# Ring pieces of eight tiles, and the last four ring tiles as x alone

### Which function is being tuned?

```python
# x: (1024, 12500) f32 of zeros and ones, W: (128, 12500) f32
entities = einsum('be,le->bl', x, W)
s = sum(x, axis=1)
s_safe = where(s != 0, s, 1.0)
scale = where(s != 0, 1.0 / s_safe, 1.0)
y = entities * scale[:, None]
```

### What does the change do?

The ring is filled in pieces of 8 tiles. The pieces of the ring now end with tile 87; tiles 88 to 91 come as x alone, one transfer each, and their W is loaded with that of the last five tiles, behind the first piece. ScalarE converts the tiles from 84 on one at a time instead of in pairs. VectorE's sixth check stands ahead of `finish(2)` and `finish(3)`.

```diff
@@ -24,15 +24,17 @@
 SLOTS = 2
 DEEP = SLOTS * UNIT
 RING = 24
-PIECE = 6
+PIECE = 8
 MAIN = 3 * RING
-TAIL = (4, 4, 4, 2, 2, 2, 1, 1)
+TAIL = (4, 4, 4, 2, 2)
 PIECES = (PIECE,) * (MAIN // PIECE) + TAIL
 LOOP = MAIN + sum(TAIL)
-UNITS = LOOP // UNIT
+X_ONLY = DEEP
+UNITS = (LOOP + X_ONLY) // UNIT
 W_LAST_BEHIND = 0
 
 LAST = 5
+W_LAST = X_ONLY + LAST
 FINAL = ((0, 2, 0, LAST),) + tuple((b, b + 1, 0, LAST) for b in range(2, 7)) + ((7, 8, 0, 3), (7, 8, 3, LAST))
 
 CHECKED = tuple((k, k + 1) for k in range(6)) + ((6, 8),)
@@ -51,7 +53,7 @@
 
 def edges(short, B, L):
 
-    shapes = [(short, B + L), (P, LAST * L)]
+    shapes = [(short, B + L), (P, W_LAST * L)]
     shapes += [(P, (b1 - b0) * (j1 - j0) * P) for b0, b1, j0, j1 in FINAL]
     at, table = 0, []
     for rows, cols in shapes:
@@ -64,7 +66,7 @@
     B, L = out.shape
     BANKS = B // P
     ROW = B + L
-    short = E - (LOOP + LAST) * P
+    short = E - (LOOP + W_LAST) * P
     table = edges(short, B, L)
     PART = L + 1
     N = 2 * PART
@@ -83,6 +85,8 @@
         at = FIRST_TILE[k] * P * ROW
         return loop[at:at + PIECES[k] * P * ROW].rearrange("(p j f) -> p j f", p=P, j=PIECES[k])
 
+    x_only = loop[LOOP * P * ROW:LOOP * P * ROW + X_ONLY * P * B].rearrange("(k p f) -> k p f", k=X_ONLY, p=P)
+
     with ExitStack() as ctx:
         def sb(name, shape, dt):
             return ctx.enter_context(nc.sbuf_tensor(name, shape, dt))
@@ -92,7 +96,7 @@
 
         xw = sb("xw", [P, RING, ROW], F32)
         xw_short = sb("xw_short", [P, 1, ROW], F32)
-        w_last = sb("w_last", [P, LAST, L], F32)
+        w_last = sb("w_last", [P, W_LAST, L], F32)
         x_final = sb("x_final", [P, BANKS, LAST, P], F32)
         x_ring = sb("x_ring", [P, DEEP, B], F32R)
         parts = sb("parts", [P, DEEP, N], F32R)
@@ -117,13 +121,13 @@
 
 
 
-        WHOLE = LOOP + LAST
+        WHOLE = LOOP + W_LAST
         room = xw.rearrange("p r f -> p (r f)")
         w_full = tiles(room[:, 0:(WHOLE + 1) * (L + 1)], WHOLE + 1)
         x_full = room[:, (WHOLE + 1) * (L + 1):(WHOLE + 1) * (L + 1) + B]
 
         short_in = sem("short_in")
-        piece_in = [sem(f"piece_in_{k}") for k in range(len(PIECES))]
+        piece_in = [sem(f"piece_in_{k}") for k in range(len(PIECES) + X_ONLY)]
         tiles_in = sem("tiles_in")
         w_last_in = sem("w_last_in")
         final_in = [sem(f"final_in_{k}") for k in range(NF)]
@@ -187,7 +191,7 @@
             nc.gpsimd.memset(one[:, :], 1.0)
             nc.gpsimd.memset(low_max[:, :], 0.0).then_inc(ones_set, 1)
 
-            for k, n in enumerate(PIECES):
+            for k, n in enumerate(PIECES + (1,) * X_ONLY):
                 pool.wait_ge(piece_in[k], 16)
                 pool.sem_inc(tiles_in, n)
             for d, (b0, b1) in enumerate(DONE[:POOL_DONE]):
@@ -208,7 +212,12 @@
                 j = FIRST_TILE[k] % RING
                 sp.dma_start(xw[:, j:j + n, :], piece(k)).then_inc(piece_in[k], 16)
                 if k == W_LAST_BEHIND:
-                    sp.dma_start(w_last[:, :, :], tiles(edge(1), LAST)).then_inc(w_last_in, 16)
+                    sp.dma_start(w_last[:, :, :], tiles(edge(1), W_LAST)).then_inc(w_last_in, 16)
+            for k in range(X_ONLY):
+                old = LOOP + k - RING
+                sp.wait_ge(dve_checked, used(old // UNIT))
+                sp.wait_ge(x_ready, in_ring(old))
+                sp.dma_start(xw[:, (LOOP + k) % RING, 0:B], x_only[k]).then_inc(piece_in[len(PIECES) + k], 16)
             for k, (b0, b1, j0, j1) in enumerate(FINAL):
                 sp.dma_start(x_final[:, b0:b1, j0:j1, :],
                              edge(2 + k).rearrange("p (b j f) -> p b j f", b=b1 - b0, f=P)).then_inc(final_in[k], 16)
@@ -235,20 +244,13 @@
                                      xw[:, bass.ds(DEEP * i % RING + slot(s), UNIT), 0:B],
                                      ACT.Copy).then_inc(x_ready, UNIT)
 
-            def unit_singly(i, s):
-                u = SLOTS * i + s
-                act.wait_ge(products_done, used(u - SLOTS))
-                for j in range(UNIT):
-                    act.wait_ge(tiles_in, UNIT * u + j + 1)
-                    at = (UNIT * u + j) % RING
-                    nc.scalar.activation(x_ring[:, slot(s) + j:slot(s) + j + 1, :], xw[:, at:at + 1, 0:B],
-                                         ACT.Copy).then_inc(x_ready, 1)
-
-            with act.Fori(0, UNITS // SLOTS - 1) as i:
+            with act.Fori(0, LOOP // DEEP - 1) as i:
                 for s in range(SLOTS):
                     unit(i, s)
-            unit(UNITS // SLOTS - 1, 0)
-            unit_singly(UNITS // SLOTS - 1, 1)
+            for t in range(LOOP - DEEP, LOOP + X_ONLY):
+                act.wait_ge(tiles_in, t + 1)
+                act.wait_ge(products_done, used((t - DEEP) // UNIT))
+                nc.scalar.activation(x_ring[:, t % DEEP, :], xw[:, t % RING, 0:B], ACT.Copy).then_inc(x_ready, 1)
 
             for k, b, j0, j1 in CONVERTED:
                 act.wait_ge(final_in[k], 16)
@@ -322,9 +327,9 @@
             low_sum(xw_short[0:short, :, 0:B], 0, 1, rows=short).then_inc(dve_checked, 2)
 
             dve.wait_ge(w_last_in, 16)
-            split(w_last[:, :, :], parts_last[:, :, :], 2).then_inc(parts_last_ready, 1)
-
-            with dve.Fori(0, UNITS // SLOTS) as i:
+            split(w_last[:, X_ONLY:, :], parts_last[:, :, :], 2).then_inc(parts_last_ready, 1)
+
+            with dve.Fori(0, LOOP // DEEP) as i:
                 for s in range(SLOTS):
                     u = SLOTS * i + s
                     at = DEEP * i % RING + slot(s)
@@ -335,6 +340,16 @@
                     dve.wait_ge(dve_checked, used(u - 2))
                     low_sum(xw[:, bass.ds(at, UNIT), 0:B], u + 1, s).then_inc(dve_checked, 1)
 
+            for u in range(LOOP // UNIT, UNITS):
+                dve.wait_ge(products_done, used(u - SLOTS))
+                at = UNIT * u - LOOP
+                split(w_last[:, at:at + UNIT, :], parts[:, slot(u):slot(u) + UNIT, :],
+                      u + 3).then_inc(parts_ready, UNIT)
+                dve.wait_ge(tiles_in, UNIT * u + UNIT)
+                dve.wait_ge(dve_checked, used(u - 2))
+                at = UNIT * u % RING
+                low_sum(xw[:, at:at + UNIT, 0:B], u + 1, u % 2).then_inc(dve_checked, 1)
+
             def check(c):
                 for k in range(*CHECKED[c]):
                     dve.wait_ge(final_in[k], 16)
@@ -382,9 +397,9 @@
             check(4)
             add_pair(1)
             invert(1)
+            check(5)
             finish(2)
             finish(3)
-            check(5)
             finish(4)
             finish(5)
             dve.wait_ge(inverse_done, len(DONE))
@@ -424,7 +439,7 @@
             pe.wait_ge(parts_ready, 1)
             multiply(x_ring[0:short, SHORT_SLOT, :], parts[0:short, SHORT_SLOT, :],
                      first=True).then_inc(products_done, 2)
-            with pe.Fori(0, LOOP // DEEP) as i:
+            with pe.Fori(0, UNITS // SLOTS) as i:
                 for s in range(SLOTS):
                     for j in range(UNIT):
                         t = DEEP * i + slot(s) + j
@@ -491,9 +506,11 @@
     for n in PIECES:
         loop.append(np.concatenate([x_tiles[at:at + n], w_tiles[at:at + n]], axis=2).transpose(1, 0, 2))
         at += n
+    loop += [x_tiles[t] for t in range(LOOP, LOOP + X_ONLY)]
     ends = [np.concatenate([x_t[:short], w_t[:short]], axis=1), side_by_side(w_tiles[LOOP:])]
     for b0, b1, j0, j1 in FINAL:
-        x_end = x_tiles[LOOP + j0:LOOP + j1, :, b0 * P:b1 * P].reshape(j1 - j0, P, b1 - b0, P)
+        first = LOOP + X_ONLY
+        x_end = x_tiles[first + j0:first + j1, :, b0 * P:b1 * P].reshape(j1 - j0, P, b1 - b0, P)
         ends.append(x_end.transpose(1, 2, 0, 3).reshape(P, -1))
     nc = bacc.Bacc("TRN2", target_bir_lowering=False, num_devices=1)
     arrays = {"loop": np.concatenate([part.reshape(-1) for part in loop]),
```

More of the change, by code:

```diff
@@ L277, in _ @@
                 load_w(WHOLE, 1, tiles(edge(0)[:, B:], 1), rows=short)
-                load_w(LOOP, LAST, tiles(edge(1), LAST))
+                load_w(LOOP, W_LAST, tiles(edge(1), W_LAST))
                 for k, n in enumerate(PIECES):
@@ L295, in _ @@
                     t += count * n
+                with act.Fori(0, X_ONLY) as k:
+                    load_x(k + t, x_only.rearrange("k p (b f) -> k p b f", f=P)[k])
+                t += X_ONLY
                 with act.Fori(0, LAST) as j:
```

### What does the profiler show before the change?

One profiled execution on the slowest core, in us unless ns is written; L12 is line 12 of the kernel. 1 busy time (PEld: TensorE's weight loads), 2 busy tenths in 40 slices (PEclk: granted clock), 3 DMA queues, 4 the chain that ended last, 5 costly groups with the idle time before them and its releaser, 6 DMA issues.

```text
span 144.7 us, 2776 instructions
## 1 busy us (share of the span) xinstructions
PE 103.8 (72%) x785; PEld 98.2 (68%) x785; DVE 94.5 (65%) x222; ACT 96.2 (66%) x63; POOL 3.7 (3%) x15
## 2 busy tenths in 40 slices
PE   0310599959679595959779595958869996999980
PEld 0310598849588584849678484859768885988970
DVE  0302978858484957758484956848489795878693
ACT  3203648768484958758484957848489796889971
POOL 1000000000000000000000000000000000000071
PEclk9999999999999999999999999999999999999996
DMA  6989999998989898999999999999999999999913
GB/s 183 413 367 458 443 413 466 390 474 382 482 375 489 375 482 382 474 398 459 405 451 413 443 428 428 436 420 466 390 418 433 438 423 405 423 405 404 384 45 118
DMA packets 4853, 58.16 MB, mean 402 GB/s; under 512 B 542, under 2 KB 1310, under 8 KB 2546
## 3 DMA queue, kind: packets, MB, share of 16 engines
q1 hardware_dynamic: 4706, 57.93, 95.0%
q10 hardware_dynamic: 144, 0.20, 0.4%
HBM read 57.60 MB, written 0.52 MB: 402 GB/s over the span
## 4 chain that ended last, share of the span: by engine, by line
DMA 63%; PE 14%; ACT 8%; DVE 6%; issue 5%; DVEq 1%; SPq 1%; ACTq 0%; POOLq 0%
DMA xw<-loop 54%; PE acc L415 14%; DMA w_last<-ends 8%; ACT x_ring L234 8%; DVE y_sum L347 2%; DVE dve_out L314 1%; DVE parts L307 1%; DVE parts L309 1%; DVE parts_last L307 1%; DVE row_sum L356 0%; DVE row_sum L371 0%; DVEq L307 0%; SPq L202 0%; DVEq L327 0%; ACTq L234 0%
## 5 line engine op out<-in xcount | busy, mean ns | idle before, releaser
L415 PE MATMUL acc<-parts,x_ring 128*128 128x258 f32 (+1 forms) x744 | 98.8, 290 | 36.7 <-ACT x_ring L234 22.7
L415 PEld LDWEIGHTS acc<-parts,x_ring 128*128 128x128 f32 (+1 forms) x744 | 93.3, 193 | 42.0 <-issue 27.5
L234 ACT ACTIVATE x_ring<-xw 128x2048 fp32r (+1 forms) x45 | 84.9, 1912 | 40.7 <-POOLq L192 28.6
L314 DVE SCALAR_TENSOR_TENSOR dve_out<-xw 128x1024 bf16 x46 | 56.1, 1219 | 0.0
L307 DVE CAST parts<-xw 128x256 fp32r x46 | 13.5, 294 | 29.3 <-POOLq L192 21.2
L309 DVE TENSOR_TENSOR parts<-xw,parts 128x256 fp32r<-128x256 f32 x46 | 19.6, 426 | 4.8
L197 POOL TENSOR_SCALAR y<-y_sum,row_sum 128x128 f32<-128x128 f32 x5 | 3.2, 645 | 137.3 <-DVE row_sum L356 137.2
L307 DVE CAST parts_last<-w_last 128x640 fp32r<-128x640 f32 x1 | 0.8, 820 | 7.7 <-DMA w_last<-ends 7.7
L255 ACT ACTIVATE x_last<-x_final 128x640 fp32r<-128x640 f32 (+2 forms) x10 | 5.6, 623 | 0.2
L415 PE MATMUL acc<-parts_last,x_last 128*128 128x258 f32 x40 | 5.0, 282 | 0.0
L415 PEld LDWEIGHTS acc<-parts_last,x_last 128*128 128x128 f32 x40 | 4.9, 189 | 0.0
(11 more groups left out here) (21 smaller groups left out, 4.6 us busy)
## 6 DMA issues: line engine op xcount, KB each, us to landing
xw<-loop SPq DMA_DIRECT2D x12, 3456.0 KB, 26.2
xw<-loop SPq DMA_DIRECT2D x3, 2304.0 KB, 25.9
xw<-loop SPq DMA_DIRECT2D x3, 1152.0 KB, 26.1
x_final<-ends SPq DMA_DIRECT2D x5, 320.0 KB, 23.1
xw<-loop SPq DMA_DIRECT2D x2, 576.0 KB, 24.5
x_final<-ends SPq DMA_DIRECT2D x1, 640.0 KB, 26.2
xw_short<-ends SPq DMA_DIRECT2D x1, 378.0 KB
w_last<-ends SPq DMA_DIRECT2D x1, 320.0 KB, 12.0
```

Source lines behind the costliest of these rows:

```text
L234: nc.scalar.activation(x_ring[:, slot(s):slot(s) + UNIT, :], xw[:, bass.ds(DEEP * i % RING + slot(s), UNIT), 0:B], ACT.Copy).then_inc(x_re ...
L314: return nc.vector.scalar_tensor_tensor(tiles(dve_out[0:rows, buf, 0:n * f // 2], n), low(words[:, :, 0:f // 2]), 0.0, low(words[:, :, f / ...
L415: return nc.tensor.matmul(acc[:, b, 0:N], x, parts, start=first, stop=last)
```

### How long did it take before?

| what | value |
|---|---|
| median time | 146.54 us |
| profiled execution's own time | 146.53 us |
| its span in the profile | 144.7 us |
| PE busy | 103.8 us (72%) |
| DVE busy | 94.5 us (65%) |
| ACT busy | 96.2 us (66%) |
| DMA queue of the loads | 57.93 MB, 95.0% of 16 engines |
| granted TensorE clock | 0.992 |

### Did it help?

New time over old: 1.0065, so slower.

| what | before | after |
|---|---|---|
| median time, 18 runs each | 146.46 us (146.29 to 146.69) | 147.35 us (146.58 to 148.52) |
| ratio after to before, 95% interval | | 1.0065 (1.0042 to 1.0088) |
| profiled execution's own time | 146.53 us | 147.29 us |
| its span in the profile | 144.7 us | 145.5 us |
| granted TensorE clock, mean of the profile | 0.992 | 0.958 |

The median moved by 0.9 us, and the spread grew from 0.4 to 1.9 us. In a second set of 12 runs on another occasion the changed kernel had a median of 146.74 us, ratio 1.0039 (1.0013 to 1.0065), so it is slower in both.

A forecast was written before the change was run, and what follows sets the result against it. Transfers bound the steady part, TensorE the end: 106.8 plus four turns of 4.37, 4.09, 8.1 and 4.96 us gives 141.5 against 140.32, so the end moves by about 1.1 us: 147.6 us, range 146.8 to 148.2.

The forecast's parts named there:

- the pile: Last main piece, tiles 64 to 71: eight tiles unprocessed instead of six, so TensorE has no pause for data from 106.8.
- The landing: Last piece of the main part, ending with tile 71: lands at 104.75 instead of 104.15.
- the W moved ahead: 0.26 MB of W loaded ahead of the last main piece: delays its landing by 0.6 us.
- the same rate for longer rows: Ring transfers: nothing expected from longer rows, since 12 late tiles took 1.38 us each, nearly as pieces of six did.
- The closing stretch: TensorE from 106.8: four turns of 4.37 us, 4.09 for tiles 80 to 83, 8.1 for eight single tiles, 4.96 for final products.
- The tail: Last tiles: eight single ones run without the bubble, 8.1 us; all x lands near 137.5 as before.
- bubbles saved: TensorE's eight single tiles: no bubble of 0.3 us a turn, 0.6 us saved, counted in the sum.
- Moving the sixth check: VectorE's closing chain: putting the check ahead of two finishes leaves the chain as long as it was.

The follow-up runs named there:

- one piece of eight: Changed kernel with pieces of six up to tile 59, one of four, and one of eight for tiles 64 to 71: 149.0 us, ratio 1.0183.

### Why was the prediction right?

**The main cause: eight tiles that land at once near 105 us are more work than the last 40 us have slack for.** Of the whole change, the longer pieces alone cost 0.8 us in one comparison and 1.4 us in the other. The prediction said that the last piece of the main part lands no earlier for being larger, that eight tiles instead of six are then unprocessed, and that TensorE from there on has no pause for data. The runs bear this out. With the piece size alone put back to six, the changed kernel took 145.97 us instead of 147.35 (18 runs) or 146.74 (12 runs, another occasion). With the piece size alone changed to eight, the old kernel took 147.25 instead of 146.46. With only the last piece of eight cut into two of four, the changed kernel took 145.95 us. The wait of ScalarE for data that stood at 120.69 before is back near 121 in both kernels in which the pile is gone (1.51 and 0.33 us long). TensorE's times give the size: with pieces of six, 26 tiles and a wait of 1.27 us took 33.10 us, from 106.65 to the last product; with pieces of eight, 28 tiles without such a wait took 34.13 us, from 107.06 to 141.19. Where the last piece of eight was taken up 0.3 us before the last piece of six (104.33 against 104.59), that leaves 0.7 to 0.8 us.

**The landing: 104.75 forecast, 104.24 and 105.01 measured** in the two profiles of the changed kernel, 104.33 in the one with eight extra products on TensorE (104.15 before). The forecast put it 0.6 us behind the old one for the W moved ahead; two of the three came 0.1 and 0.2 us behind it, and why not 0.6 isn't known. The forecast of the same rate for longer rows held: 10.92 us for eight tiles, 8.21 us for six, both 1.37 us a tile, some 431 GB/s. The Trainium skill, in "DMA: Bandwidth & Descriptors", section Bandwidth, has larger transfers come closer to the peak (341 GB/s at 1 MB, 425 at 16 MB, measured on another issuing path). No gain from it shows here between 3.5 and 4.7 MB a transfer.

**The closing stretch: sized too long by 0.5 us.** The prediction added 4.09 us for tiles 80 to 83 and 8.1 us for the eight single ones, 12.2 us, where 96 products without a break took 11.70. The step that failed is the price of a product: eight products were taken as 1.01 us, as long as a single conversion, where they took 0.96. The busy time of 4.06 us for 32 products gives the same 1.01 us when it is divided (127 ns each), but it holds the full length of the last product once (290 ns in the mean of the profile before). Back to back they come every 0.12 us: (11.70 - 0.29) / 95 = 0.120, and (5.03 - 0.29) / 39 = 0.122 for the last 40. A turn of four tiles that breaks off therefore loses 4.38 - 32 x 0.122 = 0.5 us, not the 0.3 us that the profile lists as idle.

**The tail was said to cancel; it gains 0.5 us.** The prediction set 0.6 us of W moved ahead against 0.6 us of bubbles saved. With pieces of six the new tail takes 145.97 us against 146.46. The first wait that counts came 0.43 us later (121.12 against 120.69), and from that wait to the last product it took 139.75 - 121.12 = 18.6 us instead of 140.32 - 120.69 = 19.6.

**What the prediction left out: the clock.** Its 147.6 us had no term for TensorE's clock. With pieces of eight TensorE idles 2.4 to 2.5 us between pieces, and behind some of these gaps the granted clock falls to 0.50, 1.2 GHz (0.50 from 96.00 to 98.80 in one profile, 0.51 from 107.20 to 110.60 in another), which costs 1.3 to 1.5 us of TensorE's time. The Trainium skill tells of the same kind of thing in "TensorE: Matmul & The Clock Gate", section "HAM oscillation — how this bites in real kernels": products that wait for a DMA after each burst restart throttled, with waits of some 3 to 5 us in its case. The traces agree in kind, but waits of 1.95 to 2.5 us were enough here, and only some of them were followed by a drop. In the steady part this loss is swallowed by the next wait for data. Behind the gap ahead of the last piece nothing swallows it: a profile of a run of 147.94 us has the drop there, and its products up to the last 40 took 30.51 us, against 29.10 in two profiles without it. With eight extra products, which nothing reads, put into that gap, eleven of 12 runs lay between 146.43 and 146.82 us, and one at 148.46; without them, beside it, eight of 12 lay between 146.50 and 146.84. So it is shown what a drop there costs, but not that filling the gap prevents it.

**And a later start of the data.** The run of 147.29 us that was profiled first has no drop in the closing stretch. Its first piece was handed over at 16.25 us instead of 15.47 to 15.57 in the two later profiles, and the last piece of eight, at 105.01 instead of 104.24 to 104.33, was still as late. That is some 0.7 us, about what this run took over one of 146.65 us. What delayed the first piece isn't known.

**The sum, put right.** From the kernel before: -0.5 us for the new tail (145.97 against 146.46) and +0.7 us for the pile (some 146.65 for an undisturbed run, against 145.97; the profiled run of 146.65 us has the eight extra products, and eight of 12 runs without them lie around the same time). The two together would have left the change at +0.2 us, near the bound of no difference. On top come +1.3 to 1.4 us in the runs with a drop in the closing stretch and some 0.65 us in a run with late data. Of 30 runs of the changed kernel 16 lie between 146.5 and 147.1 us and 14 between 147.29 and 148.52. The two that were profiled are both of the 14, one with late data and one with a drop; how the other twelve divide isn't shown. The median of the first 18 falls between the two groups, on runs of 147.29 and 147.41 us, and that makes the measured 0.9.

So the forecast of slower was right and the pile-up is real, but that the number came close is luck. The prediction had the last product end at 141.5 us; with the pile alone it ended at 140.52 (the run of 146.65 us). Of this 1.0 us, 0.4 is the landing and some 0.6 the closing stretch (34.7 us forecast from the first product of the last piece of eight, 34.13 measured). The drop of the clock and the late data, which the prediction didn't have, made up for it in the median.

**Moving the sixth check** ahead of two finishes was said to change nothing at the end. The start of VectorE's last multiply stood 142.12 - 140.32 = 1.80 us behind the last product before and 142.95 - 141.19 = 1.76 us after. No run tried it alone.

**Still open:** what made the data late from the first piece on in the run of 147.29 us, and what lifts two of nine runs of the kernel with the cut piece, and two of four with one piece of eight, by over 1 us.

### What carries over to other kernels?

In a kernel whose steady part is bound by transfers, the last large transfer sets how much work is left when the data has nearly all come. Transfer size should shrink ahead of that point, not at it, and a larger one must show a better rate in the trace to be worth anything. Longer transfers also make longer idle gaps on TensorE, and a drop of the clock behind a gap was free here where data was awaited anyway (145.81 us at a mean clock of 0.964) and paid in full where it wasn't (147.94 against 146.65 us); so read the granted clock by stretch, not by its mean. A busy time of a short burst holds the full length of its last product: price products from long unbroken runs.

### What did the hardware show that I had not expected?

Gaps of TensorE of 1.6 to 1.8 us between pieces were not followed by a drop in any of the profiles (means 0.992 and 0.999 with pieces of six); single runs without a profile had means down to 0.976 with pieces of six, and where their clock fell isn't known. Gaps of 1.95 to 2.5 us sometimes were, and the same program met them at different gaps from run to run (41.54, 74.29 and 96.13 in one profile, 51.68, 73.51 and 106.29 in another). A gap of 5.58 us was followed by one at once. Each cost 1.3 to 1.5 us: a turn of 4.06 us took 5.36 to 5.60. At the start of a run the recorded clock doesn't tell the pace: in the kernel before, the first 20 products behind a gap of 8.16 us took 3.92 us, 0.196 us each, at a recorded 1.00. The spread of the kernel's time, 0.4 us with pieces of six and 1.9 us with pieces of eight, was the sign that something differed from run to run; it was the drop in one profiled run and late data in another.
